# Filling the pipeline of a grouped-convolution block: a split first load, later constants, more dummy matmuls, weight preparation in four pieces

### What is the reference?

```python
# x: (32, 56, 56, 128) float32
z  = (x - mean_c(x)) / sqrt(var_c(x) + 1e-6)            # over the 128 channels
h  = relu(bn1(conv1x1(z, w1)))                          # 128 -> 64
h  = relu(bn2(conv3x3(h, w2, feature_group_count=32)))  # 64 -> 64, 32 groups
h  = bn3(conv1x1(h, w3))                                # 64 -> 128
x1 = x + relu(h + z)
u  = (x1 - mean_c(x1)) / sqrt(var_c(x1) + 1e-5)         # per pixel, a token of 128
# ffn(u): thresholds and first hits of u give 8 x 40 features per token; two banks of
# three 40 x 40 layers (relu between), selected by flags of u; results rounded into one-hots
out = x1 + ffn(u)        # ffn returns u plus the one-hots and a carry
```

### Which lines change?

- Group 0's x comes in two transfers, of 4 and 3 tiles, each with its own semaphore; the statistics of tiles 0 to 3 wait for the first alone.
- ScalarE issues the constants' DMA behind its first table load and activation, not ahead of them.
- The opening dummy matmuls are 10 instead of 6; in three steps of the fill a further dummy matmul stands behind conv1.
- `split_layer0` (the preparation of layer 0's weights in three bf16 parts) ran as one block at VectorE's step 7; now its pieces stand in steps 4, 5, 6 and 7, and it has a semaphore of its own.
- ScalarE's roots of groups 3 and 4 stand one step earlier, behind the window writes of steps 3 and 4.
- GpSimd's three small operations on a group's scales (`scales`) stand in another order: the one on row 2 is last.

```diff
@@ -79,8 +79,9 @@
 LAST_FREE = 3
 
 
-WARM = 6
-KEEP_WARM = 5
+FIRST_TILES = 4
+WARM = 10
+KEEP_WARM, WARM_GAPS = 5, 3
 STEPS = GROUPS + 12
 
 
@@ -205,6 +206,8 @@
         early_loaded = sem("early_loaded")
         late_loaded = sem("late_loaded")
         warm_ready = sem("warm_ready")
+        x_begun = sem("x_begun")
+        l0_steps = sem("l0_steps")
         x_loaded = [sem(f"x_loaded{v}") for v in range(RING)]
         rows_copied = [sem(f"rows_copied{v}") for v in range(RING)]
         out_stored = [sem(f"out_stored{v}") for v in range(RING)]
@@ -244,7 +247,7 @@
 
         BN3_DIAG = 3
         CONV3_SETUP = BN3_DIAG + 1 + 2 * NO
-        N_SETUP = CONV3_SETUP + 9 + UNITS + 2
+        N_L0 = 9 + UNITS + 2
         N_BN = 5
         N_CLEARED = 7
         BN_SCALE1, BN_SCALE2, BN_SCALE3 = 0, 2, 3
@@ -283,7 +286,11 @@
                         sp.wait_ge(x1_steps, 2 * (g - RING + 1))
                     if g == 2:
                         sp.dma_start(late_sb[:], late).then_inc(late_loaded, 16)
-                    sp.dma_start(x_sb[:, v].rearrange("p j c -> p (j c)"), x[g]).then_inc(x_loaded[v], 16)
+                    if g == 0:
+                        sp.dma_start(x_sb[:, v, 0:FIRST_TILES].rearrange("p j c -> p (j c)"), x[g, :, 0:C * FIRST_TILES]).then_inc(x_begun, 16)
+                        sp.dma_start(x_sb[:, v, FIRST_TILES:NJ].rearrange("p j c -> p (j c)"), x[g, :, C * FIRST_TILES:NT]).then_inc(x_loaded[v], 16)
+                    else:
+                        sp.dma_start(x_sb[:, v].rearrange("p j c -> p (j c)"), x[g]).then_inc(x_loaded[v], 16)
 
                 def copy_rows(g):
 
@@ -421,7 +428,7 @@
                     v = g % RING
                     pe.wait_ge(feat_steps, N_FEAT * (g + 1))
                     if g == 0:
-                        pe.wait_ge(setup_steps, N_SETUP)
+                        pe.wait_ge(l0_steps, N_L0)
                     if g >= GROUPS - LAST_FREE:
 
                         pe.wait_ge(h2_ready, 2 * GROUPS)
@@ -508,6 +515,7 @@
                         at(step - 5, GROUPS, conv2, -1)
                         at(step - 2, KEEP_WARM, keep_warm)
                         at(step - 2, GROUPS, conv1)
+                        at(step - 2, WARM_GAPS, keep_warm)
                         at(step - 5, GROUPS, conv3)
                     elif step < DRAINS:
                         at(step - 5, GROUPS, conv2, 0)
@@ -546,9 +554,9 @@
             @block.scalar
             def _(act):
 
-                act.dma_start(early_sb[:], early).then_inc(early_loaded, 16)
                 act.wait_ge(warm_ready, 1)
                 nc.scalar.activation(warm[:], warm[:], ACT.Sqrt)
+                act.dma_start(early_sb[:], early).then_inc(early_loaded, 16)
 
                 def zt_out(g):
 
@@ -656,9 +664,12 @@
                     if step < FILLED:
                         at(step - 2, GROUPS, normalise_act, 0)
                         at(step - 2, GROUPS, normalise_act, 1)
-                        at(step - 1, GROUPS + BEHIND, roots)
+                        if step < 4:
+                            at(step - 1, GROUPS + BEHIND, roots)
                         at(step - 3, GROUPS, win_out, 0)
                         at(step - 3, GROUPS, win_out, 1)
+                        if step in (3, 4):
+                            at(step, GROUPS + BEHIND, roots)
                         at(step - 2, GROUPS, zt_out)
                         at(step - 5, GROUPS, h2_out)
                     elif step < DRAINS:
@@ -728,9 +739,9 @@
                     pool.wait_ge(ln_steps, N_LN * (n + 1))
                     nc.gpsimd.tensor_scalar(rs_sb[:, w, 3].rearrange("p (n j) -> p n j", n=2), stats[:, w, :, 0:NJ, 1], -1.0, 1.0,
                                             ALU.mult, ALU.mult).then_inc(rs_steps, 1)
-                    nc.gpsimd.tensor_scalar(rs_sb[:, w, 2], rs_sb[:, w, 0], 1.0, 1.0, ALU.mult, ALU.add).then_inc(rs_steps, 1)
                     pool.wait_ge(rs_steps, N_RS * n + 1)
                     nc.gpsimd.tensor_tensor(rs_sb[:, w, 1], rs_sb[:, w, 0], rs_sb[:, w, 3], ALU.mult).then_inc(rs_steps, 1)
+                    nc.gpsimd.tensor_scalar(rs_sb[:, w, 2], rs_sb[:, w, 0], 1.0, 1.0, ALU.mult, ALU.add).then_inc(rs_steps, 1)
 
                 def base_pool(g, part):
 
@@ -802,38 +813,41 @@
                         nc.vector.tensor_copy(w3_sb[row:row + 1, o], p3[row:row + 1, C:2 * C]).then_inc(setup_steps, 1)
                         nc.vector.memset(h2_sb[row:row + 1, :, o], 1.0).then_inc(setup_steps, 1)
 
-                def split_layer0(_):
...
+                def split_layer0(_, at_part):
+
                     part, wide, src = l0_part, l0_rest, l0_raw
                     pick = [kc[0:FB, K_PART + n:K_PART + n + 1] for n in range(3)]
+                    if at_part == 0:
+                        nc.vector.tensor_copy(ident_bf[:], ident).then_inc(l0_steps, 1)
+                        nc.vector.tensor_copy(first_bf[:], first_hit).then_inc(l0_steps, 1)
+                        dve.wait_ge(rings_cleared, N_CLEARED)
+                        ones_cols = feat[:].rearrange("p v (t f) -> p v t f", f=FW)[:, :, 0:NJ, F_ONE:F_ONE + 3]
+                        for v in range(RING):
+                            last = nc.vector.memset(ones_cols[:, v], 1.0)
+                        last.then_inc(l0_steps, 1)
+                    elif at_part == 1:
+                        dve.wait_ge(late_loaded, 16)
+                        nc.vector.tensor_copy(part[:, 0], src).then_inc(l0_steps, 1)
+                        dve.wait_ge(l0_steps, 4)
+                        nc.vector.tensor_tensor(wide[:], src, part[:, 0], ALU.subtract).then_inc(l0_steps, 1)
+                        dve.wait_ge(l0_steps, 5)
+                        nc.vector.tensor_copy(part[:, 1], wide[:]).then_inc(l0_steps, 1)
+                        dve.wait_ge(l0_steps, 6)
+                        nc.vector.tensor_tensor(part[:, 2], wide[:], part[:, 1], ALU.subtract).then_inc(l0_steps, 1)
+                    elif at_part == 2:
+                        dve.wait_ge(l0_steps, 7)
+                        nc.vector.tensor_scalar(wide[:], part[:, 0], pick[0], None, ALU.mult).then_inc(l0_steps, 1)
+                        dve.wait_ge(l0_steps, 8)
+                        nc.vector.scalar_tensor_tensor(wide[:], part[:, 1], pick[1], wide[:], ALU.mult, ALU.add).then_inc(l0_steps, 1)
+                    else:
+                        dve.wait_ge(l0_steps, 9)
+                        to = [(FW * t, l0_sb[FW * t:FW * t + FW, 0:2, :, U0 * t:U0 * t + U0].rearrange("p a s n -> p (a s) n"), 0, 4) for t in range(UNITS)]
+                        to += [(0, l0_sb[0:FW, 2, :, U0 * a:U0 * a + U0], 2 * a, 2) for a in range(2)]
+                        for row, dst, first, n in to:
+                            rows, cols = slice(row, row + FW), slice(U0 * first, U0 * (first + n))
+                            nc.vector.scalar_tensor_tensor(dst, part[rows, 2, cols].rearrange("p (s n) -> p s n", n=U0), pick[2][rows],
+                                                           wide[rows, cols].rearrange("p (s n) -> p s n", n=U0),
+                                                           ALU.mult, ALU.add).then_inc(l0_steps, 1)
 
                 def pair_of(tiles, i):
 
@@ -844,7 +858,9 @@
                 def stats1(g, i):
 
                     pair, v = divmod(g, RING)
-                    if i == 0:
+                    if g == 0 and i == 0:
+                        dve.wait_ge(x_begun, 16)
+                    if i == (FIRST_TILES // 2 if g == 0 else 0):
                         dve.wait_ge(x_loaded[v], 16 * (pair + 1))
                     last = nc.vector.bn_stats(stats[:, v, 0, 2 * i:2 * i + 2].rearrange("p t s -> p (t s)"), pair_of(x_sb[:, v], i))
                     if i == NPAIR - 1:
@@ -943,7 +959,7 @@
                         nc.vector.tensor_copy(f[:, :, F_HI:F_MID].rearrange("p t (a n) -> p t a n", n=3), spread(yv[:], 3)).then_inc(feat_steps, 1)
                     elif part == 3:
                         if g == 0:
-                            dve.wait_ge(setup_steps, N_SETUP)
+                            dve.wait_ge(l0_steps, N_L0)
                         dve.wait_ge(feat_steps, k + 5)
                         nc.vector.tensor_tensor(hits[:], flags[:, :, NIBBLE:64], first_bf[:, None, :].to_broadcast([P, NJ, 3 * NIBBLE]),
                                                 ALU.mult).then_inc(feat_steps, 1)
@@ -1026,11 +1042,12 @@
                         at(step - 2, GROUPS, stats1, 3)
                         at(step - 2, GROUPS + BEHIND, moments)
                         at(step - 4, 1, fold_conv3)
+                        at(step - 4, 1, split_layer0, 0)
+                        at(step - 5, 1, split_layer0, 1)
                         if step == FILLED - 1:
                             at(step - 1, GROUPS, stats1, 0)
                     elif step < DRAINS:
                         at(step - 12, GROUPS, post, 5)
```

(3 more changed lines are left out.)

### Where does the old version spend its time?

One profiled execution on the slowest core, in us unless ns is written; L12 is line 12 of the kernel. 1 busy time (PEld: TensorE's weight loads), 2 busy tenths in 40 slices (PEclk: granted clock), 3 DMA queues, 4 the chain that ended last, 5 costly groups with the idle time before them and its releaser, 6 DMA issues.

```text
span 177.9 us, 4385 instructions; the slowest of 8 cores (172.6 to 177.9 us)
## 1 busy us (share of the span) xinstructions
PE 158.3 (89%) x1410; PEld 90.8 (51%) x1410; DVE 146.4 (82%) x642; ACT 115.4 (65%) x237; POOL 95.8 (54%) x221
## 2 busy tenths in 40 slices
PE   7729879987999999999999999999999999869850
PEld 3224432543455564647555565654656575746620
DVE  0386596689798979797998989797899898999982
ACT  3035974558597969689596969767686546445620
POOL 8466542315414839093763919377455362729940
PEclk9975978999999999999999999999999999999996
DMA  4990472053132312225250312204031202022234
GB/s 107 255 298 15 75 231 57 2 156 126 33 95 67 109 46 60 89 107 156 103 161 0 125 36 102 53 4 158 2 125 28 107 4 103 0 107 103 103 128 184
DMA packets 6582, 16.98 MB, mean 95 GB/s; under 512 B 928, under 2 KB 2848, under 8 KB 6560
## 3 DMA queue, kind: packets, MB, share of 16 engines
q1 hardware_dynamic: 6416, 16.56, 29.6%
q10 hardware_dynamic: 144, 0.15, 0.5%
HBM read 7.13 MB, written 6.42 MB: 76 GB/s over the span
## 4 chain that ended last, share of the span: by engine, by line
PE 72%; DVE 10%; ACT 6%; issue 4%; DMA 3%; POOL 3%; DVEq 0%; POOLq 0%; ACTq 0%
PE p L398 21%; PE pm L469 15%; PE p L415 12%; PE pt L356 6%; PE p L373 6%; PE ph L455 5%; PE p L486 4%; DMA x_sb<-x_dram 3%; ACT h_sb L585 3%; POOL z_sb L760 2%; PE ph L432 1%; PE pt L500 1%; ACT zt_sb L559 1%; DVE o_sb L1011 1%; DVE stats L849 1%
## 5 line engine op out<-in xcount | busy, mean ns | idle before, releaser
L746 POOL TENSOR_SCALAR o_sb<-o_sb,rs_sb 128x128 f32<-128x128 f32 x88 | 47.0, 546 | 0.0
L729 POOL TENSOR_SCALAR rs_sb<-stats 128x14 f32<-128x14 f32 x19 | 4.5, 238 | 69.4 <-DVE rs_sb L896 69.4
L469 PE MATMUL pm<-h_sb,late_sb 123*126 123x256 f32 (+1 forms) x168 | 39.3, 357 | 1.7 <-ACT h_sb L639 1.2
L398 PE MATMUL p<-win,late_sb 128*32 128x448 f32 x336 | 39.4, 560 | 1.3 <-issue 1.3
L631 ACT ACTIVATE h_sb<-ph 123x512 f32<-123x512 f32 (+1 forms) x39 | 20.3, 520 | 18.4 <-PE ph L455 18.2
L760 POOL TENSOR_SCALAR z_sb<-x_sb,rs_sb 128x128 f32<-128x128 f32 x60 | 30.2, 516 | 2.7 <-POOL rs_sb L733 2.7
L469 PEld LDWEIGHTS pm<-h_sb,late_sb 123*126 123x126 f32 x168 | 26.3, 189 | 5.6 <-issue 1.7
L849 DVE BATCH_NORM_STATS2 stats<-x_sb 128x6 f32<-128x256 f32 x56 | 21.8, 411 | 5.8 <-DMA x_sb<-x_dram 5.6
L585 ACT ACTIVATE h_sb<-p,bn_bias,bn_scale 64x448 f32<-64x448 f32 x28 | 20.2, 721 | 9.7 <-PE p L398 9.1
L415 PE MATMUL p<-w_sb,h_sb 128*64 128x128 f32 x392 | 24.5, 276 | 1.0 <-ACT h_sb L585 0.9
L415 PEld LDWEIGHTS p<-w_sb,h_sb 128*64 128x64 f32 x392 | 21.1, 137 | 5.4 <-ACT h_sb L585 4.4
(11 more groups left out here) (93 smaller groups left out, 229.3 us busy)
## 6 DMA issues: line engine op xcount, KB each, us to landing
x_sb<-x_dram SPq DMA_DIRECT2D x14, 448.0 KB, 4.2
out_dram<-o_sb SPq DMA_DIRECT2D x14, 448.0 KB, 2.5
win<-win SPq DMA_DIRECT2D x24, 114.0 KB, 3.0
late_sb<-late_dram SPq DMA_DIRECT2D x1, 544.0 KB, 9.6
win<-win SPq DMA_DIRECT2D x4, 85.5 KB, 2.6
early_sb<-early_dram ACTq DMA_DIRECT2D x1, 145.0 KB, 6.2
```

The lines of the kernel that those rows point to most:

```text
L398: last = nc.tensor.matmul(p2[32 * b:32 * b + 32, 0:NH].rearrange("p (k a) -> p k a", k=NK), v2_sb[:, h, dx + 1, HALF * o:HALF * o + HALF], ...
L469: last = nc.tensor.matmul(ph1[0:UNITS * U1, first:first + n], l1_sb[:, p], h0_sb[:, c, n * p:n * p + n], start=(p == 0), stop=(p == 1))
L746: last = nc.gpsimd.tensor_scalar(o_sb[:, v, j], o_sb[:, v, j], rs_sb[:, w, 2, NJ + j:NJ + j + 1], rs_sb[:, w, 1, NJ + j:NJ + j + 1], ALU.m ...
```

### What were the times without the change?

| | |
|---|---|
| time, median of 3 runs | 179.56 us (179.25 to 180.41) |
| profiled execution, its own time | 179.67 us |
| span of cores 0, 2, 4, 6 in it | 172.7, 172.9, 172.6, 174.1 us |
| span of cores 1, 3, 5, 7 in it | 177.9, 176.6, 176.6, 176.3 us |
| busy share of the slowest core, 1 | TensorE 89%, VectorE 82%, ScalarE 65%, GpSimd 54% |
| chain that ended last, core 1 | TensorE 72%, VectorE 10%, ScalarE 6%, DMA 3%, GpSimd 3% |
| granted TensorE clock at 12 to 16 us | core 0: 1.00; core 1: 0.50 |
| granted TensorE clock at 24 to 30 us | core 0: 1.00; core 1: 0.72 |
| granted TensorE clock at 40 to 165 us | both 1.00 |
| constants, 145 KB | 6.2 us from issue to landing |
| late weights, 544 KB | 9.6 us from issue to landing |

### What was predicted before the run?

The slowest cores were taken to lose their time in the fill, with mostly TensorE bounding the chain from group 0's conv2. Clock 3.1, load 0.8 and root 0.3 us sum to 4.2 us, giving 175.3 us, range 173.9 to 177.2.

### Faster or slower?

Change in run time: +2.1%.

The changed kernel takes 183.34 us (median of 4 runs, 181.92 to 184.19), the kernel before beside it 179.41 us: a ratio of 1.0212, with a 95% interval of 1.0119 to 1.0305. It is slower. The forecast was 175.3 us. (Medians here are of all runs of a kernel, ratios of its undisturbed runs; two runs were far off, one of ten with the roots put back, 199.54 us, and one of four with the preparation in one block, 204.22 us, where the median given is of the other three.)

The account below looks back on a forecast made before the run.

Parts of the forecast that it names:

- the moved root: ScalarE in the fill: group 3's root no longer waits behind group 1's copy and group 2's normalising; 0.3 us gained.
- The load: Split first x: statistics start on 256 of 448 KB, but first moments need constants issued near 2.3 us; 0.8 us net.
- The clock: TensorE through conv2 of group 0: eight more dummy passes end near 11.3 us, ahead of the transposes; full clock, 3.1 us.
- The slowest core: Core 1 starts group 0's conv2 5.1 us behind core 0; what its fill gains reaches the end nearly whole.
- these copies: Ahead of conv2, which also waits for the window rows' DMA; named beside the root's 0.3 us, with no time of its own.
- the pieces of layer 0's preparation: VectorE: splitting the layer 0 work fills idle time and is not on this chain; no gain or loss.
- The rival that the forecast named: Constants queue beside x and late weights, landing near 12 us; clock falls again, 183 us; slower by over 1%: 0.04.

### Why was the prediction wrong?

The forecast was 175.3 us, 4.2 us faster; the kernel became 3.9 us slower, 183.34 against 179.41 us.

**The main cause is the root of group 4 on ScalarE, which now stands ahead of group 2's copy out of PSUM.** The root is the square root that a group's normalising needs; the copy hands a group's transposes to conv1. The root waits for VectorE's variances of group 4. On the slowest core the transposes of group 2 end at 20.26 us, the root starts at 22.53 us after waiting 2.13 us, and the copy follows at 22.77 us; TensorE idles 3.04 us for it, and its granted clock is 0.50 in the transposes and the first part of the conv2 that come next (1.70 us instead of 0.93, 3.24 us instead of 2.46). The change moved two roots, those of groups 3 and 4. With the two alone put back the kernel takes 179.04 us, a ratio of 0.9986 to before (0.9940 to 1.0033). With the two roots alone moved in the kernel before it takes 182.16 us, a ratio of 1.0157 (1.0107 to 1.0206). No run moves one of them without the other. Group 3's root waits too, 0.84 to 1.58 us in the changed kernel, ahead of group 1's copy; but with the two moved alone it waits 0 to 1.02 us and group 4's 1.02 to 2.01 us, and on the slowest core there group 3's does not wait at all. The Trainium skill (TensorE: Matmul & The Clock Gate, section "Architectural detail: the array is 16× 32×32, not 1× 128×128") calls the queues of ScalarE and VectorE strict FIFO. The trace agrees: the input of group 2's copy was ready 2.5 us before it started.

**The step that failed: the moved root was counted as a gain of 0.3 us.** I looked at group 3's root alone, which had stood behind a copy and a normalising, and did not ask of group 4's root when its own input comes. The trace before answers that without a run: group 4's variances were computed at 24.41 us on core 1, and group 2's copy, which the root now precedes, began at 21.89 us. An operand that comes 2.5 us after the start of what it is put ahead of can only hold it up. For group 3's root the same two times showed no harm (variances done at 18.40 us, group 1's copy begun at 18.41 us); there it was the earlier front that made the copy ready ahead of them, at 15.72 against 16.67 us.

**Why the wait is so long.** VectorE works in program order too. Ahead of group 4's variances stand a piece of layer 0's preparation (1.4 us), group 3's inverse, the preparation of conv3's weights and the first statistics of group 5. With the preparation back in one block behind them the time is 181.62 us, and the root still waits 1.09 to 2.62 us: on that kernel's slowest core for group 5's x, which VectorE needs for the statistics ahead of the variances. So the move made a copy of group 2 depend on the load of group 5.

**The rest of the forecast gain, 3.9 us, did not come either.** With roots and preparation put back, so that the split load, the later constants, the dummy matmuls and GpSimd's order are left, the time is 179.01 us, a ratio of 0.9974 (0.9938 to 1.0011). Its terms:

- The load, 0.8 us: the step was too small for the first root and wrong as a term of the sum. The constants were issued at 0.90 us on core 1, not near the 2.3 us that I forecast, and took 3.9 us to land, not the 6.2 us that I carried over; the first root of core 1 comes at 6.78 instead of 8.61 us. But in the changed kernel the third x starts group 2's statistics at 11.56 us, against 12.66 us before: 0.7 us of the 1.8 us is gone there.
- The clock, 3.1 us: the transposes and conv1 of group 0 did regain full clock, 0.93 and 0.96 us instead of 1.74 and 1.76 us on core 1. But the dummy matmuls, forecast to end near 11.3 us "ahead of the transposes", end between 11.3 and 12.6 us on the eight cores, and on core 1 the normalised group 0 was ready at 10.60 us and its transposes waited until 11.44 us. Without longer dummy matmuls and with the load alone the time is 179.74 us, a ratio of 0.9987 (0.9949 to 1.0026): no difference that can be measured. And 0.95 us of this term, conv2 of group 0, was to be gained on one core alone: before the change the other seven ran it in 2.46 us, at full clock, and the next slowest of them spanned 176.6 us against core 1's 177.9.
- The slowest core. I took the fast core's schedule as what a slow core would reach. The time is that of the last of eight. With the load and the dummy matmuls left, six cores begin conv2 of group 0 at 22.9 to 23.7 us, near the 22.8 us that the forecast's terms come to (26.09 less 3.3 us), but two at 25.2 and 25.5 us, behind window copies that took 4.3 us on the slowest. They set the end, 176.8 us of span against 177.9 us before. The forecast named these copies as a limit and gave them no time.

**Not the cause.** With six opening dummy matmuls as before and the rest of the change in place the kernel takes 183.95 us (ratio 1.0237, 1.0173 to 1.0300): the four further ones do not slow it. That the pieces of layer 0's preparation cost nothing was my step too. With the roots back, the kernel with the pieces (0.9986) and that without them (0.9974) can't be told apart; with the roots moved, the wait of group 4's root is 2.13 to 2.16 us with the pieces and without them 1.09 to 1.92 us on six cores and 2.22 and 2.62 us on two, and the intervals of the two ratios (1.0119 to 1.0305 with them, 1.0077 to 1.0208 without) overlap. The rival that the forecast named, constants that land late, came to 183 us, which is near the measured time by luck: on core 1 they landed at 4.8 us, and at 6.9 us before.

**Open.** On the slowest core of the changed kernel conv2 of group 2 waits 2.22 us instead of 0.94 us and runs 4.10 us instead of 2.50 us. This is 2.9 us, most of the 3.7 us by which that core's span grew, while its conv2 of group 0 starts only 0.8 us later than before (26.86 against 26.02 us; with the roots put back it starts at 24.36 us on that core, and conv2 of group 2 waits 1.73 us and runs at full clock). On the other seven cores that wait is 0.5 to 2.4 us, and they start conv2 of group 0 later than before by 1.0 to 5.1 us. The profile names no releaser for the wait, but in the code conv2 of group 2 also waits for the copies of group 3's window rows, and on all eight cores, before and after, it begins within 0.2 us of the landing of the last of them. On the slowest core that copy took 5.2 us from issue to landing instead of 4.0 us, which is nearly the whole 1.3 us by which the wait grew. On that core SyncE issued these copies at 36.31 and 36.95 us, though the rows were written by 34.04 us: in its order they stand behind the load of group 7, which waits for group 0's residual (done at 35.91 us). Before it was so too (written by 33.37 us, issued at 35.64 and 36.28 us). Why the copies take longer is open: that all cores now load in step is a guess that no run here tests. Which limit (third x, end of the dummy matmuls, window copies) holds the slowest core at 179 us once the roots are back was read from one execution only.

### What carries over to other kernels?

Before an instruction is moved ahead in an engine's order, read two times in the trace before the change: when the last operand of what moves is written, and when what it overtakes starts. If the first is later, the move is a stall for everything behind it, however idle the engine looks. Where the same change makes what is overtaken ready earlier, read both times with that shift: group 3's root looked harmless in the trace before. And where the time is that of the slowest of several cores, a gain on the core that is last today is worth only the distance to the core that will be last tomorrow.

### What did the runs show of the hardware?

- The same load does not land at the same time on all cores. Before the change the statistics of the first x began at 4.9 to 5.5 us on the even cores and at 6.9 to 7.3 us on the odd ones.
- How long dummy matmuls take varies: the same 20 passes, all begun at 0.98 us, ended between 11.23 and 12.69 us on the eight cores of one execution (the split load, later constants and dummy matmuls without the rest). On core 1 of the changed kernel the first ones are 0.85 us apart and the later ones 0.43 us, while the granted clock of the whole stretch reads 1.00.
- An idle time alone did not tell whether the clock falls. In the changed kernel TensorE idles 3.04 to 3.06 us on all eight cores while it waits for group 2's copy; from 24 to 30 us the granted clock is 0.72 on five of them and 1.00 on the other three. Ahead of conv2 of group 2 an idle time of 2.22 us is followed by 4.06 us on core 1, and one of 2.36 us by 2.46 us on core 6.
- A DMA that was moved behind other work was issued hardly later and landed earlier: on core 1 the constants, issued at 0.90 us during the table load and no longer ahead of it, took 3.9 us, and 6.2 us when they were issued at 0.73 us beside an unsplit first x.
